# A hybrid block (gated recurrence, linear recurrence, two LoRA feed-forwards) on 8 cores: vectors in a DMA of their own, VectorE's two scalar chains one after the other, state columns behind the fold

## The chip, the cores and the metric

The kernel runs on the eight cores of one Trainium2 chip. Every core works on one sequence of 512 tokens with 256 features and all weights; the cores exchange nothing. The metric is the device time of the slowest core in microseconds (us). A core has TensorE (PE, matmul), VectorE (DVE), ScalarE (ACT), GpSimd (POOL) and SyncE (SP, which issues the DMAs here). Each engine takes its own instructions in order and waits on semaphores for the others.

## The reference, cut to what matters

Layer norms in front of each part are plain; `_qlora_linear` is a 4-bit weight times a scale per group of 16, a bias, and a rank-32 product.

```python
x = x + attn_a(layernorm(x))     # project, gelu; project, conv, relu, RG-LRU; product; project
x = x + ffn(layernorm(x))        # 3 blocks of: qlora, layernorm, gelu, qlora, residual
x = x + attn_b(layernorm(x))
x = x + ffn(layernorm(x))        # the same weights again

# attn_a, the recurrence
r = sigmoid(xc @ Wa.T + ba);  i = sigmoid(xc @ Wx.T + bx)
a = exp(-8 * softplus(-Lam) * r)
h[t] = a[t] * h[t-1] + sqrt(1 - a*a) * (i * xc)

# attn_b: one step of a complex diagonal recurrence
lam_mod = exp(-exp(nu_log));  theta = exp(theta_log);  gammas = exp(gamma_log)
lam_re, lam_im = lam_mod * cos(theta), lam_mod * sin(theta)
xn_re = lam_re * x_re - lam_im * x_im + gammas * (u @ B_re.T)
xn_im = lam_re * x_im + lam_im * x_re + gammas * (u @ B_im.T)
y = 2 * (xn_re @ C_re.T - xn_im @ C_im.T) + u @ D.T
```

## The kernel before, in words

The 512 tokens are four tiles of 128, taken as two pairs j = 0 and 1. The order of work on each engine is written out by hand, one block of code for each engine; there is no scheduler.

**The front** (attn_a). SyncE loads the first pair of X, then `FOLDVEC` (two weights of 256x256 and all vectors in one tile, 536 KB), the second pair, and the rest. VectorE makes the statistics of a pair (`ln_stats(LN1, j)`), GpSimd raises the variance to the power -1/2 (`ln_rstds`), VectorE normalises (`ln_norms`), TensorE transposes (`turn_norm`) and ScalarE copies into `H`. TensorE folds the two weights of conv (`fold_conv`) and goes, in its written order, `project2(0)`, `turn_norm(LN1, 1)`, `gate_a(0)`, `project2(1)`, `gate_x(0)`, ... `gate_a(0)` waits for `G`, which VectorE and ScalarE make in `conv_out(0)`.

**Two scalar chains on VectorE.** `exp_logs` (exponentials of nu, theta and gamma; 19 linked steps on 128x12, tiles `logs`, `lex`) ends in `bfac` and `th_hi`, on which GpSimd waits. `softplus` (15 linked steps on 128x2, tile `sp`) ends in `ea`, which ScalarE's `decay` needs. Each step waits for the one before it. `beside(chain, n)` issues n steps; before, one step of each alternate.

**GpSimd's queue.** `ln_rstds(LN1, 0)`, `ln_rstds(LN1, 1)`, then `reduce_angles` and `lru_state` (sine and cosine of theta, the state `st`; about 21 us), then `ln_rstds(LN2, 0)`, and so on. The change leaves this order alone.

**Around LN2.** VectorE adds attn_a's result to `X` (L1258), does `whole_weight(0)` and `scale_weight(3)`, then the two `ln_norms(LN2, 0, ..)` with the other two updates of `X` between them, then weights 1 and 2. TensorE does `state_columns` (state times `CT`, eight matmuls of 32 rows out, L603), `turn_norm(LN2, 0)`, `fold_lru(1, 0)` (L592), `state_row` (the sum of the columns' rows, L611, which waits for ScalarE's copy `st_out`), the first feed-forward layer `ffa(0, 0, 0)`, `fold_lru(1, 1)`, `turn_norm(LN2, 1)`, and the feed-forward.

**Feed-forward weights.** A weight i passes `scale_weight(i)` (VectorE, L1150), `whole_weight(i)` (adds the LoRA product, L1170 or L1174), `weight_high(i)` (ScalarE, L704 or L771) and `weight_low(i)` (VectorE, L1185 or L1025). TensorE waits for weight 4's low part ahead of block 2's first layer.

Of the kernel before, what the change touches and what calls it, by code (L numbers as in the profile page):

```python
# [18 lines left out]
P = 128  # L19
D = 256  # L20
KC = D // P
# [5 lines left out]
NS = 512  # L27
# [59 lines left out]
def build_program(nc):  # L87
# [4 lines left out]
    rows_d = dram("bias_rows", [NROW - 1, D])  # L92
    fold_vec_d = dram("w_fold_vectors", [P, 2 * KC * D + VW])
    wp1_d = dram("w_p1", [P, KC, D])
# [11 lines left out]
    with ExitStack() as ctx:  # L106
# [25 lines left out]
        W = sb("W", [P, NW, 2, KC, D], F32R)  # L132
        FOLDVEC = sb("FOLDVEC", [P, 2 * KC * D + VW])
        WFOLD = FOLDVEC[:, 0:2 * KC * D].rearrange("p (a k d) -> p a k d", a=2, k=KC)
        vec = FOLDVEC[:, 2 * KC * D:]
        WP1 = sb("WP1", [P, KC, D])
# [60 lines left out]
        ld_x = sems("x_loaded", NPAIR)  # L197
        ld = {k: sem(k + "_loaded") for k in ("rows", "fold", "p1", "gate", "p3", "lora", "b", "c", "d")}
        ld_q, ld_sc = sems("q_loaded", NLIN), sems("scales_loaded", NLIN)
# [107 lines left out]
        @block.sync  # L307
        def _(sy):
            def pair(j):
                sy.dma_start(X[:, TPP * j:TPP * (j + 1)], x_d[:, TPP * j:TPP * (j + 1)]).then_inc(ld_x[j], 16)  # L310

            pair(0)
            sy.dma_start(FOLDVEC[:], fold_vec_d).then_inc(ld["fold"], 16)
            pair(1)
            sy.dma_start(WGATE[:], wgate_d).then_inc(ld["gate"], 16)
            sy.dma_start(WP1[:], wp1_d).then_inc(ld["p1"], 16)
            sy.dma_start(WP3[:], wp3_d).then_inc(ld["p3"], 16)
            sy.dma_start(BN[:], b_d).then_inc(ld["b"], 16)
            sy.dma_start(LORA[:, 0], lora_d).then_inc(ld["lora"], 16)
            sy.dma_start(LORA[0:(NLIN - NLO) * RANK, 1], lora2_d).then_inc(ld["lora"], 16)  # L320

            def ff_weight(i):
                sy.dma_start(QI[i][:], q_d[i]).then_inc(ld_q[i], 16)
                sy.dma_start(WF[i][:], sc_d[i]).then_inc(ld_sc[i], 16)

            ff_weight(0)
            ff_weight(1)
            sy.wait_ge(rows_zero, 1)
            sy.dma_start(rows[0:NROW - 1], rows_d).then_inc(ld["rows"], 16)
            sy.dma_start(rows[LOW_ROW:LOW_ROW + NROW - 1], rows_d).then_inc(ld["rows"], 16)  # L330
            sy.dma_start(CT[:], c_d).then_inc(ld["c"], 16)
            for i in range(2, NLIN):
                ff_weight(i)
            sy.dma_start(WD[:], dd_d).then_inc(ld["d"], 16)
            for t in range(NT):
                sy.wait_ge(x_done, NT * 3 + t + 1)
                sy.dma_start(out_d[:, t], X[:, t]).then_inc(stored, 16)
            sy.wait_ge(stored, 16 * NT)
# [3 lines left out]
        def _(pe):  # L342
# [70 lines left out]
            def fold_conv_bias():  # L413

                pe.wait_ge(ld["fold"], 16)
                for m in range(KC):
                    for k in range(KC):
                        ins = pe.matmul(XB[:, 0, m:m + 1], WFOLD[:, 1, k, m * P:(m + 1) * P], col(V_BP2, k),
                                        start=(k == 0), stop=(k == KC - 1))
                ins.then_inc(bconv_mm, 1)  # L420
# [230 lines left out]
            project3(1)  # L651
            state_columns()
            turn_norm(LN2, 0)
            fold_lru(1, 0)
            state_row()

# [13 lines left out]
            def feed_forward(use):  # L670
                ffa(use, 0, 0)
                if use == 0:
                    fold_lru(1, 1)
                turn_norm((LN2, LN4)[use], 1)
                for b in range(NBLK):
# [19 lines left out]
        def _(act):  # L695

            act.wait_ge(ld["fold"], 16)
            act.activation(sp[:, 0], vec[:, V_LAM * KC:(V_LAM + 1) * KC], ACT.Abs).then_inc(lam_abs, 1)
# [138 lines left out]
            weight_high(0)  # L837
            weight_high(1)
            act.wait_ge(state_mm, 1)
            act.activation(st_out[:], XB[:, 0, :], ACT.Identity).then_inc(state_sum, 1)  # L840
            for c in range(KC):
                h_start_high(LN2, 0, c)
            lru_row_high()
            ln_squares(LN2, 1)
            weight_high(2)
            act.wait_ge(bias_sum, 1)

            def ffn_layers(use):
                for b in range(NBLK):
                    for j in range(NPAIR):  # L850
                        ff_squares(use, b, j)
                        if (use, b, j) == (0, 0, 0):
                            ff_norms(use, b, j)
                            for c in range(KC):
                                h_start_high(LN2, 1, c)
                        else:
                            if (use, b, j) == (0, 1, 0):
                                weight_high(4)
                            if use == 0 and b and j == 0:
                                h_high(use, b - 1, 1)  # L860
                            elif use == 0 and b < NBLK - 1 and j == 1:
                                h_high(use, b, 0)
                            ff_norms(use, b, j)
                            if (use, b, j) == (0, 1, 1):
                                weight_high(5)
                        if use == 0 and (b, j) == (NBLK - 1, 1):
# [141 lines left out]
        def _(dve):  # L1008
# [296 lines left out]
            ln_stats(LN1, 0)  # L1305
            ln_norms(LN1, 0)
            dve.wait_ge(ld["fold"], 16)
            dve.tensor_scalar(gam[:], vec[:, V_GAM * KC:(V_GAM + NBLK) * KC].rearrange("p (v c) -> p v c", c=KC),
# [3 lines left out]
            dve.tensor_tensor(b13[:], vec[:, V_B1 * KC:(V_B1 + 1) * KC], vec[:, V_B3 * KC:(V_B3 + 1) * KC], ALU.add).then_inc(bias_sum, 1)  # L1312
            beside(exp_chain, 4)
            ln_stats(LN1, 1)
            for _ in range(3):
                beside(exp_chain, 1)
                beside(decay_chain, 1)
            ln_norms(LN1, 1)
            dve.wait_ge(bconv_mm, 1)
            dve.tensor_tensor(bconv[:], XB[:, 0, 0:KC], vec[:, V_CONVB * KC:(V_CONVB + 1) * KC], ALU.add).then_inc(bconv_done, 1)  # L1320
            for _ in range(7):
                beside(exp_chain, 1)
                beside(decay_chain, 1)
            dve.wait_ge(bconv_done, 1)
            conv_out(0)
            for _ in range(NS):
                beside(exp_chain, 1)
                beside(decay_chain, 1)
            conv_out(1)
# [39 lines left out]
            scale_weight(4)  # L1369
            ln_norms(LN2, 1)  # L1370
            lru_row()
            lru_weight()
            h_start_low(0, 1)
# [23 lines left out]
            def weights_beside(b, j):  # L1397
# [3 lines left out]
                elif n == 1:  # L1401
                    weight_low(3)
                    scale_weight(5)
                elif n == 2:
                    whole_weight(5)
                    weight_low(4)
                elif n == 3:
                    weight_low(5)
# [80 lines left out]
```

## Time and profile before

| | |
|---|---|
| median of 3 runs | 111.1 us (111.05 to 117.12) |
| profiled execution | 111.07 us, span of its slowest core 109.3 us (cores 107.1 to 109.3) |
| granted TensorE clock | 0.998 to 1.000 on all cores |
| busy: PE, DVE, ACT, POOL | 92%, 73%, 62%, 42% of the span |

The span is 1.8 us shorter than the execution; that part lies around the traced instructions. Times in the rows are us from the span's start. Busy shares are of the whole span, so they don't tell what is waited for at one place; the rows below do.

### The profile page before, as it was taken

The numbers are of one execution on the slowest core, as the hardware profiler recorded it, in microseconds if no ns is written. First come the engines' busy times: TensorE is split into PE (matmuls) and PEld (weight loads), VectorE is DVE, ScalarE is ACT, GpSimd is POOL, SyncE is SP. The second block draws the span as 40 slices with busy tenths as digits, with TensorE's granted clock in tenths as the row PEclk, the third lists the DMA queues.
The fourth block names the chain that finished last, engine by engine and source line by source line (L and its number), as shares of the span: only waits on it lengthen the run. The fifth ranks groups of instructions, "written<-read, shape, count | busy, mean of one in ns | idle before, by whom it ended". The sixth has DMA issues, their size and how long they took to land.

```text
span 109.3 us, 2031 instructions; the slowest of 8 cores (107.1 to 109.3 us)
## 1 busy us (share of the span) xinstructions
PE 100.9 (92%) x656; PEld 87.0 (80%) x656; DVE 79.6 (73%) x281; ACT 68.3 (62%) x179; POOL 45.4 (42%) x113
## 2 busy tenths in 40 slices
PE   6979989999999789999998998999988999999890
PEld 6967978887786467788977987987676999999790
DVE  1059966998998299998979865667757778778261
ACT  4004236599926429996988888554578688787700
POOL 6530328878887802514404314233551440441200
PEclk9999999999999999999999999999999999999999
DMA  1999999999300000000000000000000000000112
GB/s 36 158 340 342 304 270 370 326 331 339 137 0 0 0 0 6 3 0 3 0 0 0 6 0 0 0 0 0 6 0 0 0 0 0 0 12 0 48 48 96
DMA packets 3855, 8.69 MB, mean 79 GB/s; under 512 B 442, under 2 KB 964, under 8 KB 3588
## 3 DMA queue, kind: packets, MB, share of 16 engines
q1 hardware_dynamic: 3844, 8.56, 25.1%
q8 instruction: 5, 0.08, 0.3%
q14 instruction: 6, 0.05, 0.1%
HBM read 8.03 MB, written 0.52 MB: 78 GB/s over the span
## 4 chain that ended last, share of the span: by engine, by line
PE 40%; POOL 25%; ACT 11%; issue 9%; DVE 8%; DMA 5%; POOLq 1%
PE BB L546 6%; PE T L531 6%; DMA X<-x 5%; PE BB L550 5%; POOL rstd L915 4%; PE A L360 4%; POOL rstd L921 4%; PE XA L360 3%; ACT NRM L711 3%; ACT SQ L787 3%; POOL small L970 3%; PE XB L360 3%; POOL small L972 2%; POOL small L969 2%; DVE NRM L1053 2%
## 5 line engine op out<-in xcount | busy, mean ns | idle before, releaser
L921 POOL TENSOR_TENSOR rstd<-ss,mhalf 128x1 f32<-128x1 f32 x24 | 15.2, 647 | 28.6 <-ACT SQ L787 28.6
L915 POOL TENSOR_TENSOR rstd<-ve,mhalf 128x1 f32<-128x1 f32 x16 | 9.4, 594 | 19.1 <-ACT NRM L711 13.5
L810 ACT ACTIVATE G<-T,FOLDVEC,gam 128x256 f32<-128x256 f32 x24 | 12.2, 562 | 3.9 <-PE T L531 3.8
L531 PE MATMUL T<-ident,NRM 128*128 128x128 f32 x48 | 9.3, 293 | 1.4 <-ACT NRM L795 1.1
L1022 DVE CAST GH<-G 128x256 fp32r<-128x256 f32 x24 | 6.9, 293 | 5.0 <-ACT G L810 4.8
L546 PE MATMUL BB<-GH,W 128*128 128x256 f32 x64 | 10.3, 283 | 0.1
L711 ACT ACTIVATE NRM<-X,sbias 128x256 f32<-128x256 f32 x12 | 6.1, 506 | 5.6 <-DVE sbias L1035 5.5
L1025 DVE TENSOR_TENSOR GL<-G,GH 128x256 fp32r<-128x256 f32 x24 | 9.0, 418 | 0.0
L1053 DVE TENSOR_SCALAR NRM<-X,nmean,rstd 128x256 f32<-128x256 f32 x12 | 4.8, 410 | 5.7 <-POOL rstd L915 5.7
L546 PEld LDWEIGHTS BB<-GH,W 128*128 128x128 f32 x64 | 8.8, 190 | 0.2 <-ACT W L704 0.2
L531 PEld LDWEIGHTS T<-ident,NRM 128*128 128x128 f32 x48 | 5.1, 141 | 4.6 <-ACT NRM L795 4.1
L550 PE MATMUL BB<-GL,W 128*128 128x256 f32 x32 | 8.3, 314 | 0.0
L360 PE MATMUL A<-W,HH 128*128 128x256 f32 x48 | 8.1, 291 | 0.0
L592 PE MATMUL XA<-CT,BN 128*128 128x256 f32 x32 | 7.5, 382 | 0.0
L631 PE MATMUL T<-SQ 128*128 128x128 f32 x30 | 6.5, 415 | 1.0 <-DVE SQ L1301 1.0
L631 PEld LDWEIGHTS T<-SQ 128*128 128x128 f32 x30 | 6.3, 325 | 1.0 <-DVE SQ L1301 1.0
L592 PEld LDWEIGHTS XA<-CT,BN 128*128 128x128 f32 x32 | 5.8, 190 | 1.0 <-issue 0.3
L360 PEld LDWEIGHTS A<-W,HH 128*128 128x128 f32 x48 | 6.5, 190 | 0.0
L550 PEld LDWEIGHTS BB<-GL,W 128*128 128x128 f32 x32 | 5.5, 188 | 1.2
L795 ACT ACTIVATE NRM<-A,rstd 128x256 f32<-128x256 f32 x12 | 5.5, 474 | 1.4 <-POOL rstd L921 1.3
L787 ACT ACTIVATE SQ<-A,root_eps 128x256 f32<-128x256 f32 x12 | 5.7, 473 | 0.2
L360 PE MATMUL XA<-W,HH 128*128 128x256 f32 x24 | 5.2, 299 | 0.2 <-ACT HH L725 0.2
(251 smaller groups left out, 281.3 us busy)
## 6 DMA issues: line engine op xcount, KB each, us to landing
QI<-q SPq DMA_DIRECT2D x6, 256.0 KB, 13.3
WF<-scales SPq DMA_DIRECT2D x6, 256.0 KB, 13.1
BN<-lru_b SPq DMA_DIRECT2D x1, 1024.0 KB, 11.7
CT<-lru_c SPq DMA_DIRECT2D x1, 1024.0 KB, 13.6
FOLDVEC<-w_fold_vectors SPq DMA_DIRECT2D x1, 536.0 KB, 7.1
X<-x SPq DMA_DIRECT2D x2, 256.0 KB, 6.3
WGATE<-w_gates SPq DMA_DIRECT2D x1, 512.0 KB, 8.1
WP<-w_p SPq DMA_DIRECT2D x2, 256.0 KB, 8.5
```

Source lines behind the costliest of these rows:

```text
L360: pe.matmul(out, hi[:, k, i * P:(i + 1) * P], W[:, slot, wp, k, :], start=False, stop=False)
L531: ins = pe.transpose(T[:, c, (t % TPP) * P:(t % TPP + 1) * P], NRM[:, t, c * P:(c + 1) * P], ident[:])
L546: pe.matmul(h_bank(j, m), W[:, slot, wp, k, m * P:(m + 1) * P], GH[j][:, k, :], start=False, stop=False, skip_group_check=True)
L550: ins = pe.matmul(h_bank(j, m), W[:, slot, 0, k, m * P:(m + 1) * P], GL[j][:, k, :], start=False, stop=(k == KC - 1), skip_group_check=True)
L592: ins = pe.matmul(XA[:, c, :], BN[:, half, s, c * P:(c + 1) * P], CT[:, half, s, :], start=(half == 0 and s == 0), stop=(half == 1 and s = ...
L631: pe.matmul(T[:, 0, 0:P], SQ[:, 0, 0:P], SQ[:, 0, 0:P], start=True, stop=True)
L711: act.activation(NRM[:, t], X[:, t], ACT.Square, scale=1.0 / math.sqrt(D), bias=sbias[:, t:t + 1], accum_out=ve[:, t:t + 1]).then_inc(ln_v ...
L787: act.activation(SQ[:, i], ffa_bank(use, j, i), ACT.Square, bias=root_eps[:], accum_out=ss[:, t:t + 1]).then_inc(sq_done, 1)
L810: act.activation(G[j][:, c], T[:, c, 0:PT], ACT.Gelu, scale=gam[:, b, c:c + 1], bias=col(V_BET + b, c)).then_inc(g_done, 1)
L915: pool.tensor_tensor(rstd[:, t:t + 1], ve[:, t:t + 1], mhalf[:], ALU.pow).then_inc(ln_rstd, 1)
L921: pool.tensor_tensor(rstd[:, t:t + 1], ss[:, t:t + 1], mhalf[:], ALU.pow).then_inc(ff_rstd, 1)
L1025: dve.tensor_tensor(out, src, hi.bitcast(F32), ALU.subtract).then_inc(done, 1)
```

## The change

- SyncE issues the vectors (`vec`, 128x48, 24 KB) as a DMA of their own between the first pair of X and the fold weights (`WFOLD`). Waits of TensorE's bias fold, ScalarE and VectorE on the combined load become waits on `vec`.
- VectorE scales gamma and the biases and takes two steps of `exp_logs` ahead of `ln_norms(LN1, 0)`, then the rest of `exp_logs` and three steps of `softplus` ahead of `ln_stats(LN1, 1)`. `softplus` goes on alone behind it: four steps, the norms, six steps, `conv_out(0)`, the rest.
- TensorE does `state_columns` behind `fold_lru(1, 0)`, and `state_row` behind `fold_lru(1, 1)`. ScalarE's `st_out` and `lru_row_high` move to match, and VectorE's `lru_row` goes behind `lru_weight`.
- Weight 5: scaled behind `ln_norms(LN2, 1)` (before: after the second half of block 0), made whole one half-block earlier, its high part taken ahead of that half's norms.

```diff
@@ SyncE
             pair(0)
-            sy.dma_start(FOLDVEC[:], fold_vec_d).then_inc(ld["fold"], 16)
+            sy.dma_start(vec[:], vec_d).then_inc(ld["vec"], 16)
+            sy.dma_start(WFOLD[:], wfold_d).then_inc(ld["fold"], 16)
             pair(1)
@@ TensorE
             project3(1)
-            state_columns()
             turn_norm(LN2, 0)
             fold_lru(1, 0)
-            state_row()
+            state_columns()
...
                     fold_lru(1, 1)
+                    state_row()
@@ ScalarE
             weight_high(1)
+            for c in range(KC):
+                h_start_high(LN2, 0, c)
+            ln_squares(LN2, 1)
             act.wait_ge(state_mm, 1)
             act.activation(st_out[:], XB[:, 0, :], ACT.Identity).then_inc(state_sum, 1)
-            for c in range(KC):
-                h_start_high(LN2, 0, c)
-            lru_row_high()
-            ln_squares(LN2, 1)
             weight_high(2)
...
                             ff_norms(use, b, j)
+                            lru_row_high()
...
-                            if (use, b, j) == (0, 1, 0):
-                                weight_high(4)
+                            if use == 0 and b == 1:
+                                weight_high(4 + j)
...
                             ff_norms(use, b, j)
-                            if (use, b, j) == (0, 1, 1):
-                                weight_high(5)
@@ VectorE
             ln_stats(LN1, 0)
-            ln_norms(LN1, 0)
-            dve.wait_ge(ld["fold"], 16)
+            dve.wait_ge(ld["vec"], 16)
...
-            beside(exp_chain, 4)
+            beside(exp_chain, 2)
+            ln_norms(LN1, 0)
+            beside(exp_chain, NS)
+            beside(decay_chain, 3)
             ln_stats(LN1, 1)
-            for _ in range(3):
-                beside(exp_chain, 1)
-                beside(decay_chain, 1)
+            beside(decay_chain, 4)
             ln_norms(LN1, 1)
...
-            for _ in range(7):
-                beside(exp_chain, 1)
-                beside(decay_chain, 1)
+            beside(decay_chain, 6)
             dve.wait_ge(bconv_done, 1)
             conv_out(0)
-            for _ in range(NS):
-                beside(exp_chain, 1)
-                beside(decay_chain, 1)
+            beside(decay_chain, NS)
             conv_out(1)
...
             ln_norms(LN2, 1)
+            scale_weight(5)
+            lru_weight()
             lru_row()
-            lru_weight()
...
                     weight_low(3)
-                    scale_weight(5)
+                    whole_weight(5)
                 elif n == 2:
-                    whole_weight(5)
                     weight_low(4)
```

VectorE before, from the first pair's normalisation (`NRM`) to the second pair's statistics (`BN_STATS`) and its normalisation; `logs` and `lex` belong to `exp_logs`, `sp` to `softplus`:

```order
L1053 TENSOR_SCALAR NRM<-X,mv,rstd 128x256 x2
L1308 TENSOR_SCALAR gam<-FOLDVEC 128x6
L1310 TENSOR_SCALAR hb<-FOLDVEC 128x4
L1312 TENSOR_TENSOR b<-FOLDVEC 128x2
L1072 TENSOR_SCALAR logs<-FOLDVEC 128x12
L1073 TENSOR_SCALAR lex<-logs 128x12
L1073 TENSOR_SCALAR lex<-lex 128x12 x2
L1041 BN_STATS st<-X 128x6 x2
L1044 BN_AGGR mv<-st 128x2 x2
L1047 TENSOR_SCALAR ve<-mv 128x1 x2
L1079 SCALAR_TENSOR_TENSOR logs<-lex,logs 128x12
L1073 TENSOR_SCALAR sp<-sp 128x2
```

VectorE after, from the first pair's normalisation on, up to the second pair's statistics and a step behind them:

```order
L1052 TENSOR_SCALAR NRM<-X,mv,rstd 128x256 x2
L1072 TENSOR_SCALAR lex<-lex 128x12 x2
L1078 SCALAR_TENSOR_TENSOR logs<-lex,logs 128x12 x2
L1075 TENSOR_TENSOR lex<-logs 128x12
L1072 TENSOR_SCALAR lex<-logs 128x12
L1078 SCALAR_TENSOR_TENSOR lex<-lex,logs 128x12 x4
L1078 SCALAR_TENSOR_TENSOR lex<-lex 128x12
L1075 TENSOR_TENSOR lex<-lex,logs 128x12
L1072 TENSOR_SCALAR lex<-lex 128x12 x3
L1116 CAST lex<-lex 128x12
L1117 TENSOR_TENSOR logs<-lex 128x12
L1120 TENSOR_SCALAR bfac<-logs 128x4
```

```order
L1121 TENSOR_SCALAR bfac<-logs 128x4
L1122 CAST th_hi<-logs 128x4
L1072 TENSOR_SCALAR sp<-sp 128x2
L1085 RECIPROCAL sp<-sp 128x2
L1075 TENSOR_TENSOR sp<-sp 128x2
L1040 BN_STATS st<-X 128x6 x2
L1043 BN_AGGR mv<-st 128x2 x2
L1046 TENSOR_SCALAR ve<-mv 128x1 x2
L1075 TENSOR_TENSOR sp<-sp 128x2
```

Ahead of the second pair's `BN_STATS` stood four steps of `exp_logs`; now nineteen, its three closing instructions and three steps of `softplus` do, of which all but two are behind the first pair's `NRM`.

TensorE before, around LN2: the state columns (`XB<-CT,st`), the transposes of the norm (`BB<-ident,NRM`), the fold (`XA<-CT,BN`), the state row (`XB<-st_out,ones`) and the first feed-forward layer (`A<-...`):

```order
L603 MATMUL XB<-CT,st 32x256 x8
L400 MATMUL BB<-ident,NRM 128x128 x4
L592 MATMUL XA<-CT,BN 128x256 x4
L611 MATMUL XB<-st_out,ones 64x256
L355 MATMUL A<-rows_s,sel 128x256 x2
L360 MATMUL A<-W,HH 128x256 x6
L363 MATMUL A<-W,HL 128x256 x2
L360 MATMUL A<-W,HH 128x256 x2
L363 MATMUL A<-W,HL 128x256 x2
L592 MATMUL XA<-CT,BN 128x256 x4
L400 MATMUL BB<-ident,NRM 128x128 x4
L531 MATMUL T<-ident,NRM 128x128 x4
```

TensorE after, the same stretch:

```order
L401 MATMUL BB<-ident,NRM 128x128 x4
L593 MATMUL XA<-CT,BN 128x256 x4
L604 MATMUL XB<-CT,st 32x256 x8
L356 MATMUL A<-rows_s,sel 128x256 x2
L361 MATMUL A<-W,HH 128x256 x6
L364 MATMUL A<-W,HL 128x256 x2
L361 MATMUL A<-W,HH 128x256 x2
L364 MATMUL A<-W,HL 128x256 x2
L593 MATMUL XA<-CT,BN 128x256 x4
L612 MATMUL XB<-st_out,ones 64x256
L401 MATMUL BB<-ident,NRM 128x128 x4
L532 MATMUL T<-ident,NRM 128x128 x4
```

The columns stand between the first half of the fold and the first layer, where the row stood; the row stands between the second half of the fold and the transposes of the second pair.

## Rows read from the trace of the kernel before

**Rows 1.** the chain that ended last, its first piece: start us, us, what

```profile
0.73 5.42 DMA X<-x
```

**Rows 2.** waits of 0 to 45 us: total, times, longest

```profile
POOL rstd L915 <- ACT NRM L711: 4.6, 1, 4.6
```

**Rows 3.** timeline, front: start us, us, engine line op tiles xcount [idle before <-releaser]

```profile
1.17 0.41 SPq L313 DMA_DIRECT2D FOLDVEC<-w_fold_vectors  x1
...
7.06 0.27 DVE L1047 TENSOR_SCALAR ve<-mv 128x1 f32<-128x1 f32 x2
...
7.86 0.94 DVE L1053 TENSOR_SCALAR NRM<-X,mv,rstd 128x256 f32<-128x256 f32 x2 [0.53 <-POOL rstd L915]
...
8.25 0.20 ACT L698 ACTIVATE sp<-FOLDVEC 128x2 f32<-128x2 f32 x1 [6.25 <-DMA FOLDVEC<-w_fold_vectors]
...
9.06 0.17 DVE L1072 TENSOR_SCALAR logs<-FOLDVEC 128x12 f32<-128x12 f32 x1
...
9.47 0.38 DVE L1073 TENSOR_SCALAR lex<-lex 128x12 f32<-128x12 f32 x2
9.76 0.75 DVE L1041 BATCH_NORM_STATS2 st<-X 128x6 f32<-128x256 f32 x2
...
10.85 1.06 POOL L915 TENSOR_TENSOR rstd<-ve,mhalf 128x1 f32<-128x1 f32 x2 [2.50 <-DVE ve L1047]
...
11.44 0.93 DVE L1053 TENSOR_SCALAR NRM<-X,mv,rstd 128x256 f32<-128x256 f32 x2
...
13.73 0.48 DVE L1213 TENSOR_SCALAR G<-BB,bconv 128x256 f32<-128x256 f32 x1
...
14.42 1.97 PE L348 MATMUL XA<-G,WGATE 128*128 128x256 f32 x8 [0.28 <-ACT G L732]
...
15.31 0.16 DVE L1123 CAST th_hi<-logs 128x4 fp32r<-128x4 f32 x1
...
15.54 0.19 POOL L940 COPY th<-th_hi 128x4 f32<-128x4 f32 x1 [3.62 <-DVE th_hi L1123]
...
17.29 0.48 DVE L1213 TENSOR_SCALAR G<-A,bconv 128x256 f32<-128x256 f32 x1 [1.75 <-PE A L348]
```

**Rows 4.** timeline, around the second norm (LN2)

```profile
34.67 0.19 ACT L711 ACTIVATION_READ_ACCUMULATOR NRM<-X,sbias 128x1 f32 x1
...
35.02 0.69 DVE L1150 SCALAR_TENSOR_TENSOR WF<-QI,WF 128x512 f32<-128x512 int32 x1
...
37.01 0.23 POOL L982 TENSOR_SCALAR st<-small 128x4 f32<-128x4 f32 x1
...
37.80 0.41 DVE L1053 TENSOR_SCALAR NRM<-X,nmean,rstd 128x256 f32<-128x256 f32 x1 [2.09 <-POOL rstd L915]
...
41.30 0.65 PE L611 MATMUL XB<-st_out,ones 128*64 128x256 f32 x2
...
41.87 0.50 PE L355 MATMUL A<-rows_s,sel 128*128 128x256 f32 x2
```

**Rows 5.** line L603, state columns: ns min/median/max, first and last start us

```profile
L603 PE MATMUL XB<-CT,st x16: 379/379/403, 37.3 to 38.0; 128*32 128x256 f32 x16
```

**Rows 6.** timeline, the first feed-forward half

```profile
46.35 0.20 PEld L531 LDWEIGHTS T<-ident,NRM 128*128 128x128 f32 x2 [0.30 <-ACT NRM L795]
...
48.07 0.49 DVE L1022 CAST GH<-G 128x256 fp32r<-128x256 f32 x2
```

**Rows 7.** timeline, weight 4 and block 2

```profile
58.37 0.87 DVE L1185 SCALAR_TENSOR_TENSOR W<-WF,wsum,W 128x256 fp32r<-128x256 f32 x2
...
59.34 0.48 PE L355 MATMUL A<-rows_s,sel 128*128 128x256 f32 x2 [0.35 <-issue]
```

**Rows 8.** the page's slices: TensorE's granted clock in tenths

```profile
PEclk9999999999999999999999999999999999999999
```

**Rows 9.** line L631, the warm-up matmuls of 128 columns: ns

```profile
L631 PE MATMUL T<-SQ x30: 275/421/581, 1.0 to 7.3; 128*128 128x128 f32 x30
```

**Rows 10.** line L531, later transposes of 128 columns: ns

```profile
L531 PE MATMUL T<-ident,NRM x48: 270/273/331, 45.8 to 102.5; 128*128 128x128 f32 x48
```

More of the change, by code:

```diff
@@ L92, in build_program @@
     rows_d = dram("bias_rows", [NROW - 1, D])
-    fold_vec_d = dram("w_fold_vectors", [P, 2 * KC * D + VW])
+    vec_d = dram("vectors", [P, VW])
+    wfold_d = dram("w_fold", [P, 2, KC, D])
     wp1_d = dram("w_p1", [P, KC, D])
@@ L132, in build_program @@
         W = sb("W", [P, NW, 2, KC, D], F32R)
-        FOLDVEC = sb("FOLDVEC", [P, 2 * KC * D + VW])
-        WFOLD = FOLDVEC[:, 0:2 * KC * D].rearrange("p (a k d) -> p a k d", a=2, k=KC)
-        vec = FOLDVEC[:, 2 * KC * D:]
+        WFOLD = sb("WFOLD", [P, 2, KC, D])
+        vec = sb("vec", [P, VW])
         WP1 = sb("WP1", [P, KC, D])
@@ L197, in build_program @@
         ld_x = sems("x_loaded", NPAIR)
-        ld = {k: sem(k + "_loaded") for k in ("rows", "fold", "p1", "gate", "p3", "lora", "b", "c", "d")}
+        ld = {k: sem(k + "_loaded") for k in ("vec", "rows", "fold", "p1", "gate", "p3", "lora", "b", "c", "d")}
         ld_q, ld_sc = sems("q_loaded", NLIN), sems("scales_loaded", NLIN)
@@ L413, in fold_conv_bias @@
             def fold_conv_bias():
-                pe.wait_ge(ld["fold"], 16)
+                pe.wait_ge(ld["vec"], 16)
                 for m in range(KC):
@@ L695, in _ @@
         def _(act):
-            act.wait_ge(ld["fold"], 16)
+            act.wait_ge(ld["vec"], 16)
             act.activation(sp[:, 0], vec[:, V_LAM * KC:(V_LAM + 1) * KC], ACT.Abs).then_inc(lam_abs, 1)
@@ L1469 @@
         "bias_rows": whole(np.stack([biases[0], biases[2], biases[4], biases[5], np.asarray(L0_attn_a_bp3)])),
-        "w_fold_vectors": whole(np.concatenate([rows_of(w).reshape(P, -1) for w in (L0_attn_a_Wp2, np.asarray(L0_attn_a_conv_w).T)]
-                                               + [cols_of(v) for v in vectors], axis=1)),
+        "vectors": whole(np.concatenate([cols_of(v) for v in vectors], axis=1)),
+        "w_fold": whole(np.stack([rows_of(L0_attn_a_Wp2), rows_of(np.asarray(L0_attn_a_conv_w).T)], axis=1)),
         "w_p1": whole(rows_of(np.asarray(L0_attn_a_Wp1).T)),
```

## The prediction

> **What bounds the kernel now.** I read the waits of the first 45 us first. The longest single one that is not for a load is GpSimd's first power of the second norm (L915), which waits 4.6 us in all for ScalarE later on [rows 2]; so I looked at the timeline around that norm. There GpSimd is the late one: ScalarE's sum of squares for the first pair is complete at 34.67 + 0.19 = 34.86, GpSimd is still in the sine and cosine until 37.01 + 0.23 = 37.24, and VectorE, done with `scale_weight(3)` at 35.02 + 0.69 = 35.71, sits idle for 2.09 us until it can normalise at 37.80 [rows 4]. That stall is what an earlier `th_hi` could remove: GpSimd starts its angles at 15.54, after 3.62 us of idleness, when VectorE's `th_hi` of 15.31 is there [rows 3].
>
> Then the front, in the same view. The second pair's variances leave VectorE from its statistics at 9.76, GpSimd raises them at 10.85 (both done at 11.91), VectorE normalises at 11.44, makes `G` at 13.73, and TensorE's first gate starts at 14.42 with only 0.28 us of waiting. VectorE waits 1.75 us for TensorE and makes the second `G` at 17.29 [rows 3]. From there to the update of X, VectorE's own list is nearly full (the largest hole is 0.4 us), so a shift of 17.29 arrives whole at LN2. Behind LN2, TensorE, ScalarE and GpSimd pass every layer to each other and nothing waits for a clock or a load, so a shift there arrives at the end.
>
> **The change, part by part.** The sum is against the profiled execution, 111.07 us, 0.03 below the median of 111.1.
>
> *Vectors in their own load.* The combined load is issued at 1.17 [rows 3], right behind X, whose piece of the chain ends at 0.73 + 5.42 = 6.15 [rows 1]. With 24 KB behind it, `vec` should land near 6.5; VectorE asks for it once the statistics are out, at 7.06 + 0.27 = 7.33 [rows 3]. The small work ahead of the first norm is then one instruction of gamma, two of biases and two steps of the chain, together about 0.7 us by the pace below: up to about 8.0, against the first `NRM` at 7.86 before. The second `NRM` waited for GpSimd and still does. Cost 0 to 0.15, I take 0.
>
> *The logarithms' exponentials first.* A linked step of the chain takes 0.205 us: `logs` starts at 9.06, the first of the two `lex` at 9.47, two steps later [rows 3]. The two chains took turns in those slots, so alone each step still costs 0.205. Between the first pair's norm (VectorE issues its next instruction at about 8.7, since the two `NRM` end at 8.80) and the second pair's statistics stand 17 steps (3.49), three closing instructions (0.25) and three steps of softplus (0.6, the last not waited for in full): the statistics start at 8.7 + 4.3 = 13.0, **3.2 us later** than 9.76. GpSimd's order is unchanged, and `ln_rstds(LN1, 1)` stands ahead of `reduce_angles`. So `th_hi` is there at about 12.5 instead of 15.31, but GpSimd must first wait for these variances; its two powers end at 11.91 + 3.2 = 15.1, and the angles start at 15.1 instead of 15.54. **The gain of 2.8 us shrinks to 0.4.**
>
> The second pair's norms follow at 14.7 and 15.2, `bconv` at 15.5, six steps of softplus (1.2 us), and `conv_out(0)` at 16.7, 2.9 to 3.0 later than 13.73. TensorE's gate goes from 14.42 to 17.3, and the second `G` from 17.29 to 20.2: **a shift of 2.9 at the front**. VectorE's new hole ahead of 20.2 takes the rest of softplus, no more.
>
> *At LN2.* The squares of the first pair are complete at 34.86 + 2.9 = 37.7; GpSimd's state ends at 37.24 - 0.4 = 36.8 and it works off the first power at once. VectorE comes from `scale_weight(3)` at 35.71 + 2.9 = 38.6, and finds its factor ready. Its idle 2.09 us is used up: 2.9 - 2.09 = **+0.8**, norm at 38.6 instead of 37.80.
>
> *State columns and row.* Before, the columns ran in the time in which TensorE waited for the norm, so they cost nothing. Their 16 records start between 37.3 and 38.0 [rows 5]: 0.7 us, and 0.38 until the last is through. Behind the fold they stand where the row stood (0.65 at 41.30, then the layer at 41.87 [rows 4]): 0.7 against 0.57 from one to the other, and a switch back from 32-row outputs, 0.1 to 0.5; I take **+0.3**, nearest to the drain of 0.38. The row comes once more in the queue, ahead of the second pair's transposes, for 0.45 to 0.65; I take **+0.45**. Of this TensorE gets back the 0.30 us that it waited for ScalarE's norm at 46.35 [rows 6]: **-0.3**. Queued behind the row are the transposes, and behind those ScalarE's `HH`, for which VectorE's `HL`, `weight_low(2)` and the cast at 48.07 [rows 6] wait. ScalarE's copy of the row (0.38) falls into its own wait for TensorE; **+0.1**, between 0 and 0.38.
>
> *Weight 5.* `scale_weight(5)` (0.69, as L1150 [rows 4]) falls into VectorE's wait for the fold's end; without that cover it would cost up to 0.69. `whole_weight(5)` leaves the place ahead of `weight_low(4)`, whose two instructions run 58.37 to 59.24; TensorE starts block 2 at 59.34 after 0.35 us, right behind it [rows 7]. At most 0.35 comes back, but ScalarE now rounds weight 5 (about 0.65 us) ahead of that half's norms, for which the next transposes wait. I take **-0.1**, between -0.35 and +0.2.
>
> Sum: 0.8 + 0.3 + 0.45 - 0.3 + 0.1 - 0.1 = +1.25, 111.07 + 1.25 = **112.3 us**. By the small ends it is 0.6 (if the slip is 2.7) + 0.1 + 0.45 - 0.3 + 0 - 0.35 = +0.5, by the large 1.0 + 0.5 + 0.65 - 0.3 + 0.38 + 0.2 = +2.4: 111.6 to 113.5.
>
> **Rivals.**
>
> *Not slower: the slip is hidden in the stall.* Place: VectorE's 2.09 us in front of LN2. If the front slips by less than 2.09, the norm is set by GpSimd, which starts its angles 0.4 or more earlier. That needs a lone step of about 0.15 us instead of 0.205: 20 steps then cost 1.1 less, and six in front of `conv_out(0)` 0.3 less, the slip is 1.5, GpSimd starts at 14.0 and the norm comes at 37.80 - 1.5 = 36.3, or, set by VectorE, at 35.71 + 1.5 = 37.2: -0.6. With +0.45 for columns, row and weight 5, the time is 110.9. For it: nearly all of the stall is there to hide in. Against it: the pace was 0.205 with one chain alone at 9.06 to 9.47 [rows 3]. It decides at a slip of 2.09.
>
> *TensorE's clock falls.* TensorE would be idle from about 13.7 to 15.1 and, but for four transposes, to 17.3. Granted clock is full in every slice of before [rows 8], but there no such hole exists. The warm-up's records take 421 ns [rows 9] and later ones of 128 columns 273 [rows 10], start to start 0.21 us (30 from 1.0 to 7.3) against half of that: the 1.2 GHz level. At that level the three groups from 17.3 to the second `G` (1.97 us for the first eight records [rows 3], one more to the half) take 2.9 us more: the slip is 5.8, and the time 112.3 + 2.9 = 115.2. The Trainium skill ("TensorE: Matmul & The Clock Gate", The HAM clock gate) has it that the array drops to half rate when it has been idle recently and must be kept busy again to come back. By that rule the stretch behind the hole would run at 1.2 GHz; the rows show only holes that did not do it, so 1 in 10.
>
> *The vectors come late.* If `vec` lands only when the combined load did (ScalarE used it from 8.25), VectorE's norms slip to about 9.0, 0.6 more for everything: 112.9. The page "DMA: Bandwidth & Descriptors" (Anatomy of one DMA) puts about 2 us of fixed cost on a transfer. From the issue at 1.17 that would be 3.2, far ahead of 7.33, and the sum stays 112.3; the trace's 5.42 us for X lies well above that figure.
>
> **How the numbers follow.** Sum as told 0.62 (111.6 to 113.5); slip hidden 0.18 (110.0 to 111.5); clock 0.10 (113.5 to 116); vectors late 0.07 (112.2 to 113.8); something else 0.03. The likeliest gives 112.3. The range 110.5 to 114.3 leaves out most of the clock's case and the lowest of the hidden slip's. Two per cent (2.2 us) is about what a measurement can tell from no change here: above 113.3 lie the clock's case, a tenth of the sum's and a fifth of the late vectors', 0.20 with something else; below 108.9 next to nothing of any case, 0.04; within it 0.76.
>
> **What would show it.** In the trace of after: `th_hi` near 12.5 and GpSimd's angles near 15.1; the second pair's statistics near 13.0; the first gate near 17.3 and the second `G` near 20.2; VectorE without a stall ahead of LN2's first norm, at 38.6; the columns' first layer 1.1 and the cast of 48.07 1.2 to 1.5 us later; a granted clock of 1.00 throughout. I am wrong if the statistics start before 12, if LN2's norm comes before 37.8, or if the clock is below 1.00 behind 17 us.

## The result, and the profile after

| | before | after |
|---|---|---|
| median | 111.07 us (4 executions) | 112.41 us (4: 112.31 to 112.59) |
| ratio | | 1.0136, 95% interval 1.0114 to 1.0157 |
| profiled execution | 111.07 us | 112.46 us |
| spans by core | 107.1 to 109.3 us | 108.4 to 110.7 us |

Slower by 1.4%: clear of the noise, within the 2%. Forecast were 112.3 us and 110.5 to 114.3. (A ratio compares only executions within 1.5% of a kernel's fastest; that matters for one experiment below.) The number was right; the way to it was not, and the first view of the profile after shows it. Spans and granted clock by core:

```profile
core 0: 110.1 us, clock 0.985
core 1: 108.4 us, clock 1.000
core 2: 108.7 us, clock 1.000
core 3: 108.5 us, clock 1.000
core 4: 108.6 us, clock 1.000
core 5: 110.7 us, clock 0.985
core 6: 108.6 us, clock 1.000
core 7: 108.5 us, clock 0.996
```

Six cores are as long as before (median of all eight 108.6, before 108.55). Cores 0 and 5 are 1.5 and 2.1 us longer, at a mean clock of 0.985. All four executions look like that: always two cores at 0.984 or 0.985, not the same ones, and one of them the slowest. TensorE in slices of 1 us on core 5 (the stretch, its length, busy time and records, granted clock, DMA share, GB/s):

```profile
12.00:13.00 1.00, 0.26 (x2) 1.00 0.95 311
...
14.00:15.00 1.00, 0.31 (x2) 1.00 0.94 262
...
16.00:17.00 1.00, 1.00 (x5) 0.67 0.89 320
17.00:18.00 1.00, 1.00 (x4) 0.50 1.05 346
18.00:19.00 1.00, 1.00 (x4) 0.50 1.16 356
19.00:20.00 1.00, 1.00 (x4) 0.62 0.98 313
```

and of core 2, where much the same hole lies between `project2(0)` and the first gate:

```profile
12.00:13.00 1.00, 0.38 (x2) 1.00 1.12 270
...
14.00:15.00 1.00, 0.18 (x2) 1.00 1.06 275
...
16.00:17.00 1.00, 1.00 (x7) 1.00 0.99 303
17.00:18.00 1.00, 1.00 (x6) 1.00 1.01 363
```

Core 5's clock falls to the 1.2 GHz level (0.50) as the gate's matmuls begin and is whole again only after 19 us; core 2's stays whole. What the four slices lack of the full clock, 0.33 + 0.50 + 0.50 + 0.38, is 1.7 us. The first piece of the chain that ended last, in answer to [rows 1]:

```profile
0.73 3.70 DMA X<-x
```

The timeline of core 5's front, in answer to [rows 3]:

```profile
4.45 0.75 DVE L1040 BATCH_NORM_STATS2 st<-X 128x6 f32<-128x256 f32 x2 [3.17 <-DMA X<-x]
4.63 0.20 ACT L699 ACTIVATE sp<-vec 128x2 f32<-128x2 f32 x1 [2.63 <-DMA vec<-vectors]
...
10.65 0.16 DVE L1122 CAST th_hi<-logs 128x4 fp32r<-128x4 f32 x1
...
11.19 0.75 DVE L1040 BATCH_NORM_STATS2 st<-X 128x6 f32<-128x256 f32 x2
...
12.28 1.08 POOL L914 TENSOR_TENSOR rstd<-ve,mhalf 128x1 f32<-128x1 f32 x2 [5.65 <-DVE ve L1046]
...
12.92 0.89 DVE L1052 TENSOR_SCALAR NRM<-X,mv,rstd 128x256 f32<-128x256 f32 x2
...
13.30 0.19 POOL L939 COPY th<-th_hi 128x4 f32<-128x4 f32 x1
...
14.93 0.48 DVE L1212 TENSOR_SCALAR G<-BB,bconv 128x256 f32<-128x256 f32 x1
...
15.52 2.96 PE L349 MATMUL XA<-G,WGATE 128*128 128x256 f32 x8 [1.21 <-DVE G L1212]
...
20.07 0.48 DVE L1212 TENSOR_SCALAR G<-A,bconv 128x256 f32<-128x256 f32 x1 [4.18 <-PE A L349]
```

and the gate on core 2, for comparison:

```profile
15.39 1.97 PE L349 MATMUL XA<-G,WGATE 128*128 128x256 f32 x8 [1.21 <-DVE G L1212]
```

The first X pair is there at 4.43, not 6.15; the vectors are read at 4.63, not 8.25. The statistics of the second pair start 6.74 us behind those of the first (before: 9.76 - 6.17 = 3.59). `th_hi` is 2.65 us ahead of GpSimd's `th`, which waited for the second pair's powers. On core 5 the gate's eight records take 2.96 us instead of 1.97, and from their start to the second `G` it is 4.55 us (20.07 - 15.52), on core 2 2.87 (18.26 - 15.39). And around LN2, in answer to [rows 4] and [rows 6]:

```profile
36.86 0.57 POOL L914 TENSOR_TENSOR rstd<-ve,mhalf 128x1 f32<-128x1 f32 x1 [3.46 <-ACT NRM L712]
...
37.80 0.69 DVE L1149 SCALAR_TENSOR_TENSOR WF<-QI,WF 128x512 f32<-128x512 int32 x1
...
38.40 0.41 DVE L1052 TENSOR_SCALAR NRM<-X,nmean,rstd 128x256 f32<-128x256 f32 x1
...
41.87 1.07 PE L604 MATMUL XB<-CT,st 128*32 128x256 f32 x16
...
42.87 0.30 PEld L356 LDWEIGHTS A<-rows_s,sel 128*128 128x128 f32 x2 [0.41 <-issue]
...
46.46 0.19 PEld L612 LDWEIGHTS XB<-st_out,ones 128*64 128x64 f32 x2 [0.33 <-issue]
...
49.61 0.49 DVE L1021 CAST GH<-G 128x256 fp32r<-128x256 f32 x2
```

VectorE's 2.09 us of stall are gone: its norm follows `scale_weight(3)`. From the norm to the cast `GH` it is 49.61 - 38.40 = 11.21 us, before 48.07 - 37.80 = 10.27. Block 2, in answer to [rows 7]:

```profile
59.30 0.88 DVE L1184 SCALAR_TENSOR_TENSOR W<-WF,wsum,W 128x256 fp32r<-128x256 f32 x2
...
60.37 0.40 PE L356 MATMUL A<-rows_s,sel 128*128 128x256 f32 x2
```

The low part of weight 4 ends at 60.18 and TensorE's first row of block 2 starts at 60.37 with no wait noted, where it waited 0.35 us before; from the cast to this row it is 10.76 us, before 11.27, and from the cast to the end 61.1, before 61.2.

Where X landed, by core, and three points of the front (us from the span's start; starts of the instructions in the traces):

| kernel, core | first statistics | second statistics | second `G` | LN2's norm | cast `GH` | span | clock |
|---|---|---|---|---|---|---|---|
| before, 5 | 6.17 | 9.76 | 17.29 | 37.80 | 48.07 | 109.3 | 1.000 |
| before, 1 | 3.83 | 8.26 | 15.77 | 36.28 | 46.54 | 108.0 | 1.000 |
| after, 5 | 4.45 | 11.19 | 20.07 | 38.40 | 49.61 | 110.7 | 0.985 |
| after, 2 | 4.34 | 11.07 | 18.26 | 36.59 | 47.79 | 108.7 | 1.000 |

Measured from X's landing and against core 5 before, core 5 lost 4.5 us up to the second `G`; core 2, with the clock whole, 2.8. The rest, 1.7, is the clock.

### The profile page after: what moved, and what is told of

Same layout as the page of the kernel before. It is cut to its first block, busy times and chain, and to the rows that moved or that the text cites. A ratio compares the mean times of both kernels' runs of the same rounds, so it can differ in the third digit from the quotient of the medians.

```text
span 110.7 us, 2032 instructions; the slowest of 8 cores (108.4 to 110.7 us)
## 1 busy us (share of the span) xinstructions
PE 102.3 (92%) x656; PEld 87.5 (79%) x656; DVE 81.4 (74%) x281; ACT 68.3 (62%) x179; POOL 44.1 (40%) x113
## 4 chain that ended last, share of the span: by engine, by line
PE 61%; DVE 15%; ACT 8%; POOL 6%; DMA 3%; issue 3%; POOLq 0%; DVEq 0%
PE XA L593 6%; PE BB L547 6%; PE T L532 6%; PE A L349 5%; PE A L361 5%; PE BB L551 5%; POOL rstd L914 3%; DMA X<-x 3%; PE T L349 3%; PE XA L361 3%; POOL rstd L920 3%; PE XA L349 3%; ACT SQ L788 3%; DVE NRM L1052 2%; PE A L364 2%
## 5 line engine op out<-in xcount | busy, mean ns | idle before, releaser
L920 POOL TENSOR_TENSOR rstd<-ss,mhalf 128x1 f32<-128x1 f32 x24 | 15.7, 668 | 30.0 <-ACT SQ L788 30.0
L811 ACT ACTIVATE G<-T,vec,gam 128x256 f32<-128x256 f32 x24 | 12.3, 563 | 4.2 <-PE T L532 4.2
L632 PE MATMUL T<-SQ 128*128 128x128 f32 x30 | 6.0, 391 | 1.0 <-DVE SQ L1300 1.0
L632 PEld LDWEIGHTS T<-SQ 128*128 128x128 f32 x30 | 5.8, 302 | 1.0 <-DVE SQ L1300 1.0
## 6 DMA issues: line engine op xcount, KB each, us to landing
WF<-scales SPq DMA_DIRECT2D x6, 256.0 KB, 14.3
```

Source lines behind the costliest of these rows:

```text
L632: pe.matmul(T[:, 0, 0:P], SQ[:, 0, 0:P], SQ[:, 0, 0:P], start=True, stop=True)
L811: act.activation(G[j][:, c], T[:, c, 0:PT], ACT.Gelu, scale=gam[:, b, c:c + 1], bias=col(V_BET + b, c)).then_inc(g_done, 1)
L920: pool.tensor_tensor(rstd[:, t:t + 1], ss[:, t:t + 1], mhalf[:], ALU.pow).then_inc(ff_rstd, 1)
```

## The experiments

The theory after the result has three parts. (A) Moving the chain opened a hole in TensorE's work, the clock fell on some cores, and those set the time: +1.7. (B) VectorE's longer list ahead of the second pair: +2.8, less the stall. (C) The vectors' own load gives back 1.7 us on the cores where X had come late. The rival is that the slip and the moved columns alone are the +1.3 us, as forecast, and that X's landing is chance. Each kernel was timed in five rounds beside the kernel before, whose median lay at 111.03 to 111.16 us.

### 1. The hole filled

On the changed kernel, eight matmuls on zeros:

```diff
             project2(0)
+            keep_busy(4)      # pe.matmul(T[:, 0, 0:P], SQ[:, 0, 0:P], SQ[:, 0, 0:P], start=True, stop=True)
             turn_norm(LN1, 1)
+            keep_busy(4)
```

> The changed kernel, with four matmuls of the warm-up's kind (128x128 f32, zeros, into the free bank T) behind project2(0) and four more behind turn_norm(LN1, 1), so that TensorE has work in the hole between 12.3 and 15.5 us. Theory A (the hole drops TensorE's clock on some cores, and those cores set the time): granted clock 1.000 on all cores, all spans near 108.7, time 110.3 to 110.8 us. Theory B (the slip of VectorE's list alone costs the 1.3 us): the same 112.4 us as without them, since they take nothing out of VectorE's list.

Measured: **110.81 us**, ratio 0.9972 (0.9947 to 0.9998), clock 0.996 to 1.000 and spans 108.6 to 109.0 on the cores of the profiled execution, and no core below 0.994 in any of the 12. Nothing else was touched: the second statistics still stand at 11.26 on core 5, LN2's norm at 36.79. So the halved clock is worth 1.6 us, more than the whole loss of 1.3; without it the changed kernel is 0.3% faster than the one before. B as the whole explanation is out.

### 2. The vectors' load alone

On the kernel before:

```diff
-            sy.dma_start(FOLDVEC[:], fold_vec_d).then_inc(ld["fold"], 16)
+            sy.dma_start(vec[:], vec_d).then_inc(ld["vec"], 16)
+            sy.dma_start(WFOLD[:], wfold_d).then_inc(ld["fold"], 16)
```

> The kernel before with the vectors in a DMA of their own and nothing else. Theory A (this is what brought the first X pair in 1.7 us sooner on four cores and took away VectorE's wait for the combined load): X there at 3.7 to 4.5 us on all cores, spans near 108.0, time 109.8 to 110.4 us. Theory B (the X landing varies from run to run by itself, the load order is neutral): within 0.2 us of before, with some cores' X again near 6 us.

Measured: **110.71 us**, ratio 0.9965 (0.9944 to 0.9987); first statistics at 3.39 to 4.93 us, spans 107.1 to 108.3 in the profiled execution, which is the fastest of twelve (110.06). Faster, though by 0.4 us in the median and not by the 0.7 to 1.3 expected. On X's landing the profiled executions speak together: with the combined load (before and experiments 3, 4, 5, 6) the first statistics start later than 5.0 us on 17 of 40 cores, with the split one (after and the eight others) on 0 of 72, the latest at 4.93. So it is hardly chance. Why X comes through sooner when the 24 KB stand between it and the 512 KB was not tried.

### 3. The order of the chains alone

On the kernel before:

```diff
-            beside(exp_chain, 4)
+            beside(exp_chain, NS)
+            beside(decay_chain, 3)
             ln_stats(LN1, 1)
```

and softplus alone behind it, as in the change; the load stays combined.

> The kernel before with the exponentials' chain ahead of the second pair's statistics, softplus alone behind it; combined load and all else as before. Theory A (slip of 2.8 us, of which LN2's stall takes 2.1, and a clock drop on two cores or so): some cores at a granted clock of 0.985 and 1.9 us longer than the others, time 112.5 to 113.8 us. Theory B (slip only): clock 1.000 everywhere, 111.5 to 112.2 us.

Measured: **115.55 us**, ratio 1.0401 (1.0355 to 1.0447), all eight cores of the profiled execution at 0.970 to 0.985. Worse than any theory said. Here the chain starts behind the combined load and the second statistics at 11.9 to 13.5, so TensorE waits longer for the second pair's norms than in the change (2.1 to 2.5 us for 0 to 1.1 by core; on core 2 no record at all from 13 to 15 us) and every core's clock falls. On core 2 the second `G` is at 22.70, 5.5 us later than before. The two parts of the change are not additive: the split load alone gives 0.4, the order alone costs 4.4, both together with the rest cost 1.3.

### 4. and 6. The state columns and row alone, then with filling

On the kernel before; ScalarE's and VectorE's parts move with them, as in the change:

```diff
-            state_columns()
             turn_norm(LN2, 0)
             fold_lru(1, 0)
-            state_row()
+            state_columns()
```

> The kernel before with the state columns behind the fold, the state row behind the fold's second half, and ScalarE's and VectorE's parts moved with them. Theory A (before, the columns ran under GpSimd's wait but now cost TensorE about 0.45 to 0.75 us): 111.5 to 111.8 us. Theory B (TensorE has slack there too): within 0.2 us of before.

Measured: **113.30 us**, ratio 1.0187 (1.0141 to 1.0233), far above the 111.5 to 111.8. Two of its cores:

```profile
core 1: 109.7 us, clock 1.000
core 2: 111.2 us, clock 0.982
```

and TensorE of core 2 in slices:

```profile
36.00:37.00 1.00, 0.00 (x0) 1.00 0.00 0
37.00:38.00 1.00, 0.44 (x2) 1.00 0.00 0
...
39.00:40.00 1.00, 1.00 (x4) 0.50 0.00 0
```

The columns had been TensorE's work while GpSimd's powers were awaited. Taken away, TensorE has no record from 36 to 37 and the clock halves behind it, on three cores of the profiled execution. Six filling matmuls in that place, held back until weight 0 is whole so that they fall into the wait:

> The kernel with only the state columns and row moved, plus six matmuls of 128x128 zeros into the free bank XB behind project3(1), in the stretch of 1 to 2 us in which TensorE now waits for LN2's norm. Theory A (the 2.2 us of that move are two costs: 0.9 us of work in TensorE's list on every core, and 1.6 us of halved clock on some cores): clock 1.000 everywhere, 111.8 to 112.2 us. Theory B (the cost is all in TensorE's list): 113.3 us as without the six.

Measured: **112.15 us**, ratio 1.0084 (1.0053 to 1.0115), clock 0.998 to 1.000 in the profiled execution, no core below 0.996 in any of the six. So the move costs the kernel before 0.9 to 1.0 us of work in TensorE's list (from LN2's norm to the cast 11.21 us instead of 10.26) and about 1.15 us of clock, less than the 1.6 expected. The two costs of theory A are there.

### 5. Weight 5 alone

On the kernel before:

```diff
             ln_norms(LN2, 1)
+            scale_weight(5)
...
                     weight_low(3)
-                    scale_weight(5)
+                    whole_weight(5)
                 elif n == 2:
-                    whole_weight(5)
```

> The kernel before with weight 5's work moved and nothing else. Theory A (weight_low(4) stands 0.68 us sooner, TensorE's 0.35 us ahead of block 2 go, ScalarE's rounding ahead of the norms gives some of it back): 110.7 to 111.0 us, TensorE's block 2 without the 0.35 us. Theory B (ScalarE's norms now end last and take it all back): 111.1 to 111.4 us.

Measured: **111.13 us**, ratio 0.9997 (0.9979 to 1.0015): no change, the number of theory B. The move costs the stretch from LN2's norm to the cast 0.33 us (10.59 for 10.26 on core 0), and what lies behind gives it back (61.0 us from the cast to the end, before 61.2).

### 7. One line: the statistics ahead of the chain

On the changed kernel:

```diff
+            ln_stats(LN1, 1)
             beside(exp_chain, NS)
             beside(decay_chain, 3)
-            ln_stats(LN1, 1)
```

> The changed kernel with one line moved: the second pair's statistics ahead of the rest of the exponentials. Theory A (GpSimd's early start was lost to the second pair's variances, but what now sets LN2's norm is VectorE's list and what sets the time is the hole in TensorE, which stays): GpSimd starts its angles 1.2 us sooner, LN2's norm stays within 0.3 us, two or so cores at 0.985, time 112.0 to 112.5 us. Theory B (GpSimd still sets LN2): norm 1 us sooner, 111.3 us or less.

Measured: **115.63 us**, ratio 1.0399 (1.0370 to 1.0427), all cores of the profiled execution at 0.970 to 0.985. Both theories missed. VectorE on core 6 (and TensorE's transposes and first gate):

```profile
9.29 0.75 DVE L1040 BATCH_NORM_STATS2 st<-X 128x6 f32<-128x256 f32 x2 [3.20 <-DMA X<-x]
...
14.01 0.16 DVE L1122 CAST th_hi<-logs 128x4 fp32r<-128x4 f32 x1
...
15.80 0.76 PE L401 MATMUL A<-ident,NRM 128*128 128x128 f32 x4 [3.68 <-DVE NRM L1052]
...
17.69 3.75 PE L349 MATMUL XA<-G,WGATE 128*128 128x256 f32 x8 [1.14 <-DVE G L1212]
```

The second X pair lands only at 7.3 to 9.4 us. In the changed kernel the chain ran during that wait. With the statistics first, VectorE sat idle for 3.2 us on this core and the chain began behind them. The second pair's norms, which still stand behind the chain, came later for it, and TensorE's wait ahead of its transposes grew to 3.68 us (1.8 or more on every core). GpSimd's angles started at 12.3 to 14.3, on the whole no sooner than in the change (12.5 to 13.3). What stays of theory A: where GpSimd was done sooner (core 0: 31.91 for 32.84), the norm did not follow (40.67).

### 8. Both chains in turns, behind the statistics

```diff
             ln_stats(LN1, 0)
-            ln_norms(LN1, 0)
...
-            beside(exp_chain, 4)
+            beside(exp_chain, 2)
+            ln_norms(LN1, 0)
             ln_stats(LN1, 1)
-            for _ in range(3):
+            for _ in range(NS):
                 beside(exp_chain, 1)
                 beside(decay_chain, 1)
             ln_norms(LN1, 1)
...
-            for _ in range(7):
-                beside(exp_chain, 1)
-                beside(decay_chain, 1)
```

against the kernel before, with the split load; columns, row and weight 5 as before.

> The kernel before with the vectors in a DMA of their own, two steps of the exponentials ahead of the first norm, the second pair's statistics directly behind it, then all steps of both chains in turns, then the second pair's norms and conv_out(0). State columns, row and weight 5 as before. Theory A (GpSimd starts 2 us sooner than with the load alone, the second G comes only 0.5 us later, which LN2's stall takes, and the hole in TensorE stays under 1.5 us, so the clock holds): LN2's norm near 35.0, clock 1.000, time 109.0 to 109.6 us. Theory B (any delay of the second norm drops the clock on some core): 110.5 us or more.

Measured: median **111.91 us** over 12 executions of 110.18 to 112.59, 0.7% above the 111.16 of the kernel before; the ratio of 1.0015 (0.9977 to 1.0053) leaves seven of them out. That is theory B. The profiled execution is the lowest one, with the clock whole on all cores, spans of 107.8 to 108.4 and LN2's norm at 35.4 to 36.1; in it TensorE waits 1.0 to 1.3 us ahead of its transposes and 0.23 ahead of the gate. The clocks of all twelve are on record: in ten of them one to four cores stand at 0.984 or 0.985, and one of these is the slowest core each time; the other two took 110.18 and 111.17 us. So a clock drop sets the time here too. That it falls behind this hole is argued, since those ten were not traced.

### 9. The columns put back in the filled kernel

On experiment 1; row, ScalarE's and VectorE's parts go back with them:

```diff
+            state_columns()
             turn_norm(LN2, 0)
             fold_lru(1, 0)
-            state_columns()
+            state_row()
```

> The changed kernel with the eight filling matmuls in the front's hole (as in the first filled run), and the state columns, the row and ScalarE's and VectorE's parts of them back in the places of before. Theory A (the move costs 0.9 us on every core also in the changed kernel): 109.8 to 110.1 us against 110.8 with the move. Theory B (in the changed kernel GpSimd is done before LN2 and TensorE has no wait there any more, so the columns cost the same in either place): 110.6 to 110.9 us.

Measured: **111.00 us** against 110.81 with the move, just above the 110.6 to 110.9 of B and far from A. With the front late, TensorE comes to LN2 straight from `project3(1)` and has no wait in which the columns could hide; their place costs nothing (from LN2's norm to the cast 11.30 us, with the move 11.20). The 0.9 us of experiment 6 belong to the kernel before only.

### 10. to 12. A version that beats both

Against the kernel before, with the split load; columns, row and weight 5 as before:

```diff
             ln_stats(LN1, 0)
-            ln_norms(LN1, 0)
...
-            beside(exp_chain, 4)
+            beside(exp_chain, 2)
+            ln_norms(LN1, 0)
+            for _ in range(7):
+                beside(exp_chain, 1)
+                beside(decay_chain, 1)
             ln_stats(LN1, 1)
-            for _ in range(3):
+            for _ in range(NS):
                 beside(exp_chain, 1)
                 beside(decay_chain, 1)
             ln_norms(LN1, 1)
...
-            for _ in range(7):
-                beside(exp_chain, 1)
-                beside(decay_chain, 1)
```

> The kernel before with the vectors' own DMA, and both scalar chains in turns: two steps of the exponentials ahead of the first norm, seven pairs of steps in VectorE's wait for the second X pair, the second pair's statistics, the rest of the pairs, then its norms. State columns, row and weight 5 as before. Theory A (the seven pairs are hidden in the wait of 1.5 us for X, so th_hi comes 1.4 us sooner than with all pairs behind the statistics, and TensorE's hole stays under 1 us): th_hi near 11.5, second G near 15.9, clock 1.000, 109.0 to 109.6 us in nearly all executions. Theory B (VectorE's list is what binds, so the pairs cost the same in either place): 110.2 us with the clock whole, 111.9 with it halved on some core.

Measured: **109.16 us**, ratio 0.9844 (0.9807 to 0.9880), six executions of 109.05 to 109.64 without a core below 0.996, spans 106.4 to 107.3 in the profiled one. The front of core 4, where the second X pair came late:

```profile
9.14 0.75 DVE L1042 BATCH_NORM_STATS2 st<-X 128x6 f32<-128x256 f32 x2 [1.53 <-DMA X<-x]
...
12.42 0.16 DVE L1124 CAST th_hi<-logs 128x4 fp32r<-128x4 f32 x1
...
12.95 0.52 PEld L401 LDWEIGHTS A<-ident,NRM 128*128 128x128 f32 x4 [1.09 <-DVE NRM L1054]
...
13.94 1.97 PE L349 MATMUL XA<-G,WGATE 128*128 128x256 f32 x8 [0.23 <-DVE G L1214]
```

Seven pairs of steps are done when X lands; the gate starts at 13.94, and TensorE waits 0.69 us ahead of its transposes and 0.23 ahead of the gate. On core 2, with an earlier X, `th_hi` is at 11.64 and LN2's norm at 34.36. With four filling matmuls in it:

> The same with two filling matmuls behind project2(0) and two behind turn_norm(LN1, 1). Theory A (the clock holds in it anyway): the same as without them, within 0.2 us. Theory B (the clock still falls on a core in some executions): a lower median by 0.3 us or more, and a smaller spread.

**109.33 us**, the same: this clock holds by itself. And with the rest of the change on top (columns, row, weight 5):

> The whole change, but with VectorE's two chains in turns: seven pairs of steps ahead of the second pair's statistics, the rest behind them, then its norms. Theory A (with the front as the bound TensorE has no wait ahead of LN2 that would hide the state columns, so their place costs nothing, and weight 5 neither): the same as the best kernel so far within 0.3 us, 108.9 to 109.4 us. Theory B (the moved state costs 0.9 us, as in the kernel before, because the norm is there sooner now): 109.9 to 110.2 us.

**109.26 us**, ratio 0.9854 (0.9829 to 0.9878): the same again. This kernel differs from the changed one in the order of the two chains alone, and that is worth 112.41 - 109.26 = 3.15 us. In this place all the rest of the change is worth keeping or harmless; the order was the fault.

## Why the prediction was right in its number and wrong on the way

- **VectorE's slip: right.** A lone step of the chain took 0.205 us (17 steps from 7.00 to 10.50), so the rival that hides the slip in the stall had no ground. The statistics of the second pair were to come 3.2 us later, measured from X's landing they come 3.15 later; the second `G` 2.9, measured 2.8 where the clock was whole. `th_hi`'s head start over `th` (2.6 us forecast, 2.65 measured) was lost to the second pair's variances as told. That LN2's stall takes 2.1 us of it holds: from X's landing to the norm, core 2 lost 0.6 us (0.8 forecast; 32.25 for 31.63).
- **The step "Cost 0 to 0.15, I take 0" for the vectors' load failed.** I measured `vec` only against VectorE's need on the slowest core, whose X was late. The split brought X in sooner wherever it had been late: on core 5 by 1.72 us, which the sum did not have. Nor did the vectors come late, as the third rival had it: they were read at 4.63. The figure that this rival takes from the Trainium skill ("DMA: Bandwidth & Descriptors", Anatomy of one DMA) stands there for transfers that GpSimd issues. SyncE issues these, and here the 24 KB took 3.4 us from issue to landing.
- **The rival's step "the rows show only holes that did not do it, so 1 in 10" failed.** Its mechanism and place were right, its chance not, and I priced it as if it befell all the work: 2.9 us. It took 1.7 us, on two cores of eight, as the clock was whole again before the second `G`. Since the metric is the slowest core, a drop on any core is a drop in the time.
- **State columns and row: +0.55 forecast from norm to cast, +0.94 measured (11.21 for 10.27), and one term was missing.** TensorE's transposes for the two pairs before:

```profile
38.29 0.44 PE L400 MATMUL BB<-ident,NRM 128*128 128x128 f32 x2
...
45.37 0.60 PE L400 MATMUL BB<-ident,NRM 128*128 128x128 f32 x4
```

and after:

```profile
39.28 0.93 PE L401 MATMUL BB<-ident,NRM 128*128 128x128 f32 x4
...
47.04 0.66 PE L401 MATMUL BB<-ident,NRM 128*128 128x128 f32 x4
```

The first transposes start 0.88 us behind the norm, before 0.49: TensorE no longer waits there, it is itself late, out of `project3(1)`. This +0.39 was not in the sum. From them to the first layer it is 3.59 for 3.58, so the columns cost nothing and not 0.3 (their 1.00 us took the place of the row's 0.57 and of 0.45 that TensorE had waited for the norm's second half). From the layer to the second pair's transposes it is 4.17 for 3.50: the row cost 0.67 and not 0.45. From there to the cast it is 2.57 for 2.70, -0.13 where -0.3 and +0.1 were forecast. That the columns' place is not the cost here, experiment 9 shows (11.30 with them put back); with weight 5 undone too the stretch takes 11.00 (experiments 8 and 10). Most of the +0.94 comes with the stall's end.
- **Weight 5: the size right, a part of it not.** Forecast -0.1; from the cast to the end it is 0.14 less, and alone it measured 0.0 (experiment 5). `scale_weight(5)` was to be free in VectorE's wait; alone the move cost 0.33 us ahead of the cast.

Sum on core 5: -1.72 (X) + 2.8 (slip) - 2.2 (mostly the stall) + 1.7 (clock) + 0.94 (norm to cast) - 0.14 (cast to end) = +1.4, which is 110.7 - 109.3. The forecast +1.25 came from +0.8, +0.55 and -0.1; the two missed terms, -1.72 and +1.7, cancel. That the total came out is luck. Two of the prediction's own signs of being wrong are there: the second statistics start before 12 (at 11.19), and the clock is below 1.00 behind 17 us. The third, LN2's norm before 37.8, is there on the six cores with the clock whole (35.92 to 36.59), and the 38.40 of core 5 is near the 38.6 foretold only because X and the clock cancel.

The Trainium skill ("TensorE: Matmul & The Clock Gate", The HAM clock gate) tells that the array falls back to 1.2 GHz after idling and has to earn its rate again. The traces agree where it fell: behind the hole on two of eight cores, and the eight filling matmuls of experiment 1 kept it on all. On the other six it held across much the same hole, so these traces do not tell which core drops.

## What to carry to other kernels

Before a chain is put first in an engine's list, look which other engine waits for what stands behind it: here GpSimd and TensorE both needed the second pair, and the early result lay unused for 2.65 us. A chain of dependent small steps belongs in waits for loads, and two such chains in turns cost no more than one (from the second statistics to `th_hi` 4.72 us with one chain in experiment 7 and with both in experiment 8). Count the holes in TensorE that an edit opens, on all cores: removing matmuls from a wait can cost more than running them.

## What the runs showed of the hardware

- The same program with much the same hole (on core 5 1.12 us without a record, four transposes, 1.21 us without one) dropped the clock on two of eight cores in each of four executions and left it whole on the rest. Longer waits ahead of the transposes dropped it on all cores of the profiled executions (1.8 to 3.7 us in experiment 7, 2.1 to 2.5 in experiment 3). With at most 0.7 us there and 0.28 ahead of the gate (experiment 10) no core dropped in six executions.
- The kernel before drops too, but seldom: one core at 0.985 in 2 of the 74 executions timed beside the experiments (112.30 and 112.71 us).
- Eight matmuls on zeros (two groups of 1.05 us) held it: 112.41 to 110.81 us.
- GpSimd's sine and cosine took 21.7 us before (core 1, 14.04 to 35.72) and 19.9 to 21.0 us in the changed kernel (core 0 12.98 to 32.84, core 1 12.50 to 33.45). The cause is not shown: VectorE was busy 80% of this stretch on core 1 before and 82% after.
- X's first 256 KB landed up to 1.7 us sooner when the 24 KB of vectors, not the 536 KB of the combined load, were issued right behind it.
